# Constants by memset, the identity through ScalarE's queue, and the bias of the incoming state's norms on ScalarE instead of VectorE

### Which function is being tuned?

```python
xn = layernorm(x)                                   # eps 1e-5
q, k, v = xn @ Wq, xn @ Wk, xn @ Wv                 # 4 heads
g = log_sigmoid(xn @ Wgk1 @ Wgk2 + bgk2) / 16
# chunk after chunk: o = q S + inner part;  S = S * exp(sum g) + k' v
o = o * rsqrt(mean(o * o) + 1e-5) * rms_w
attn = (o * silu(xn @ Wg)) @ Wo
# two best of four experts, each two layers with a layernorm behind each
ffn = sum_top2(softmax(scores) * expert_e(xn)) + xn
out = x + attn + ffn
```

### What does the change do?

Three of the four constants that came by DMA are written by VectorE memsets; the fourth (0 to 127) comes late with the other constants. ScalarE's queue fetches the identity. ScalarE runs one Ln on a memset value ahead of its flag read and of the branch. In the norms of the branch, VectorE writes minus mean right behind the statistics, and ScalarE runs Ln, Exp, a multiply of 128x1 and the scaling of the tile one after the other, all in p_nm; ScalarE does nothing in p_st any more.

```diff
 def walk_norms(E):
     for n in range(4):
         E.p_st(ORDER[n])
-        if n:
-            E.p_nm(ORDER[n - 1])
-    E.p_nm(ORDER[3])
+        E.p_nm(ORDER[n])
     E.norms()
...
-    c_cv = con("c_cv", [128, 4], F32)
+    c_cv = con("c_cv", [128, 5], F32)
+    c_ar, s_warm = c_cv[:, 3:4], c_cv[:, 4:5]
...
     class Scalar(Stages):
         def begin(self):
+            e = self.e
+            e.dma_start(out=c_id[:, :], in_=identb).then_inc(d_ca.h, 16)
+            e.wait_ge(*dve.at("cv"))
+            e.activation(out=s_warm, in_=c_cv[:, 2:3], func=ACT.Ln,
+                         bias=c_cv[:, 0:1]).then_inc(*act.up())
             self.flag = flag_of(mybir.EngineType.Activation)
...
-        def p_st(self, c):
-            if c == ORDER[0]:
-                self.e.wait_ge(d_ca.h, CA)
-            self.rstd(s_mvp[:, c, :], s_rsp[:, 0, c:c + 1], "", c)
-
         def p_nm(self, c):
             e = self.e
-            e.wait_ge(*dve.at("nbias", c))
+            r, nb = s_rsp[:, 0, c:c + 1], s_rsp[:, 1, c:c + 1]
+            self.rstd(s_mvp[:, c, :], r, "", c)
+            e.wait_ge(*dve.at("minus mean", c))
+            e.wait_ge(*act.at("rstd", c))
+            e.activation(out=nb, in_=r, func=ACT.Identity, scale=nb).then_inc(*act.up("nbias", c))
+            e.wait_ge(*act.at("nbias", c))
             e.activation(out=p_xtm(c), in_=p_x[ORDER.index(c) % 4][:, :], func=ACT.Identity,
                          scale=s_rsp[:, 0, c:c + 1],
                          bias=s_rsp[:, 1, c:c + 1]).then_inc(*act.up("nrm", c))
...
     class Vector(Stages):
         def begin(self):
             e = self.e
+            for i, x in enumerate((EPS, LN16)):
+                e.memset(c_cv[:, i:i + 1], x)
+            e.memset(c_cv[:, 2:3], 1.0).then_inc(*dve.up("cv"))
             e.memset(s_wgk1[:, NDC * LR:], 0.0)
...
             self.stats((xt[:, 0:512], xt[:, 512:1024]), s_bn[:, n % 4, :], s_mvp[:, c, :], "", c)
-
-        def p_nm(self, c):
-            self.e.wait_ge(*act.at("rstd", c))
-            self.nbias(s_mvp[:, c, :], s_rsp[:, 0, c:c + 1], s_rsp[:, 1, c:c + 1], "nbias", c)
+            self.e.wait_ge(*dve.at("aggr", c))
+            self.e.tensor_scalar(out=s_rsp[:, 1, c:c + 1], in0=s_mvp[:, c, 0:1], scalar1=-1.0,
+                                 scalar2=None, op0=ALU.mult).then_inc(*dve.up("minus mean", c))
...
     class Pool(Stages):
         def begin(self):
             e = self.e
-            for dst, src in ((c_cv[:, :], cvals), (c_id[:, :], identb)):
-                self.load(dst, src, d_ca)
             e.wait_ge(*dve.at("wgk2 zero"))
...
-            for dst, src in ((c_mask[:, :], maskU), (c_ls[:, :], lstrict),
+            for dst, src in ((c_mask[:, :], maskU), (c_ls[:, :], lstrict), (c_ar, cvals),
...
-    cvals = np.zeros((128, 4), np.float32)
-    cvals[:, 0] = EPS
-    cvals[:, 1] = LN16
-    cvals[:, 2] = 1.0
-    cvals[:, 3] = np.arange(128)
+    cvals = np.arange(128, dtype=np.float32).reshape(128, 1)
```

More of the change, by code:

```diff
@@ L650, in emit @@
     resetb = din("resetb", [128, 512], BF16)
-    cvals = din("cvals", [128, 4])
+    cvals = din("cvals", [128, 1])
     tokid = din("tokid", [128, NT], I32)
@@ L829, in emit @@
     d_ca, d_c0, d_c1 = sem("consts_a_in"), sem("consts_0_in"), sem("consts_1_in")
-    CA, C0, C1 = 2 * 16, 4 * 16, 11 * 16
+    CA, C0, C1 = 16, 4 * 16, 12 * 16
     d_x, d_wk, d_wq = sems("xp_in", 4), sems("wk_in", 2), sems("wq_in", 2)
@@ L2144, in lists2 @@
             e.tensor_copy(out=r_sl[:, 0:2, :], in_=r_sf[:, 0:2, :])
-            e.tensor_scalar(out=r_oh[:, :], in0=r_sf[:, 0, :], scalar1=c_cv[:, 3:4], scalar2=None,
+            e.tensor_scalar(out=r_oh[:, :], in0=r_sf[:, 0, :], scalar1=c_ar, scalar2=None,
                             op0=ALU.is_equal)
```

### Where does the old version spend its time?

One profiled execution on the slowest core, in us unless ns is written; L12 is line 12 of the kernel. 1 busy time (PEld: TensorE's weight loads), 2 busy tenths in 40 slices (PEclk: granted clock), 3 DMA queues, 4 the chain that ended last, 5 costly groups with the idle time before them and its releaser, 6 DMA issues.

```text
span 1131.2 us, 19756 instructions; the slowest of 8 cores (1103.7 to 1131.2 us)
## 1 busy us (share of the span) xinstructions
PE 972.4 (86%) x5474; PEld 479.4 (42%) x5474; DVE 634.7 (56%) x1295; ACT 568.0 (50%) x1104; POOL 185.5 (16%) x220
## 2 busy tenths in 40 slices
PE   0755678999878989998999989999969999998982
PEld 0223334444444444444454444444434555553431
DVE  2564755301265258735885479632236887876662
ACT  2666755204454356545745434321226777776672
POOL 4000000200100010101000114233121333232111
PEclk9987899999989999999999999999999999999996
DMA  9317100993432556542752773679995655555253
GB/s 163 100 56 149 38 1 1 209 154 66 86 74 75 66 110 87 94 113 65 139 77 76 116 118 68 192 263 341 363 282 173 103 95 95 103 91 100 39 74 57
DMA packets 50419, 132.08 MB, mean 117 GB/s; under 512 B 6480, under 2 KB 18816, under 8 KB 49760
## 3 DMA queue, kind: packets, MB, share of 16 engines
q0 software_dynamic: 30768, 78.76, 39.0%
q1 hardware_dynamic: 8016, 26.74, 7.2%
q10 hardware_dynamic: 11520, 25.17, 6.6%
HBM read 131.47 MB, written 53.32 MB: 163 GB/s over the span
## 4 chain that ended last, share of the span: by engine, by line
PE 54%; DVE 14%; ACT 11%; issue 11%; DMA 8%; DVEq 1%; ACTq 1%; POOLq 0%; SPq 0%
PE pb L1172 8%; PE pb L1220 7%; PE pb L1307 6%; DMA out<-s_y,s_list 5%; PE pb L1007 5%; PE pb L987 3%; DVE p_L L1811 3%; PE pb L1191 3%; ACT s_hT L1721 3%; PE pb L1344 3%; PE pb L1206 3%; PE pb L1384 3%; DMA out<-s_xr 2%; PE pb L1258 2%; PE pb L1265 2%
## 5 line engine op out<-in xcount | busy, mean ns | idle before, releaser
L1344 PE MATMUL pb<-s_we,s_xgT 128*128 x496 | 117.7, 392 | 9.6 <-issue 6.0
L1384 PE MATMUL pb<-s_we,s_hT 128*128 x496 | 118.7, 383 | 2.3 <-ACT s_rf L1413 2.3
L1220 PE MATMUL pb<-s_wv,s_xnT 128*128 128x512 bf16 x448 | 106.6, 383 | 7.1 <-ACT s_L L1575 4.7
L1172 PE MATMUL pb<-s_wg,s_xnT 128*128 128x512 bf16 x448 | 101.6, 382 | 2.4 <-ACT s_silu L1608 2.3
L1307 PE MATMUL pb<-s_wo,s_ogl 128*128 128x512 bf16 x448 | 101.4, 379 | 1.3 <-DVE s_xr L2238 0.7
L2037 DVE SCALAR_TENSOR_TENSOR s_W<-s_W,s_eb,pb 128x512 bf16<-128x512 bf16 x112 | 78.3, 741 | 41.9 <-PE pb L1265 41.0
L1721 ACT ACTIVATE s_hT<-pb,s_gbs 128x128 bf16<-128x128 bf16 x248 | 92.4, 458 | 4.8 <-PE pb L1371 3.3
L2553 POOL DMA_INDIRECT out<-s_y,s_list x31 | 49.1, 1583 | 191.5 <-DVE s_rf L1765 156.1
L1344 PEld LDWEIGHTS pb<-s_we,s_xgT 128*128 128x128 bf16 x496 | 49.8, 100 | 72.1 <-issue 18.0
L987 PE MATMUL pb<-s_wk,p_xT 128*128 128x512 bf16 x288 | 74.9, 412 | 5.6 <-DVE p_kdT L1832 5.2
L1738 ACT ACTIVATE s_z<-pb,s_rf 128x512 bf16<-128x512 f32 x62 | 44.8, 773 | 54.9 <-DVE s_rf L1765 54.9
(11 more groups left out here) (222 smaller groups left out, 1667.9 us busy)
## 6 DMA issues: line engine op xcount, KB each, us to landing
wb_d<-W POOLq DMA_DIRECT2D x32, 512.0 KB, 12.3
s_we<-wb_d ACTq DMA_DIRECT2D x64, 256.0 KB, 11.2
s_xr<-x_tm ACTq DMA_DIRECT2D x16, 512.0 KB, 7.8
p_x<-xp_tm SPq DMA_DIRECT2D x14, 512.0 KB, 4.6
out<-s_xr SPq DMA_DIRECT2D x14, 512.0 KB, 7.5
s_x<-x_tm POOLq DMA_DIRECT2D x12, 512.0 KB, 6.3
og_d<-s_ogT POOLq DMA_DIRECT2D x12, 512.0 KB, 3.4
s_ogl<-og_d SPq DMA_DIRECT2D x12, 512.0 KB, 9.3
```

The lines of the kernel that those rows point to most:

```text
L1172: t = e.matmul(out=bk[bi], lhsT=s_xnT[(b + 1) % 2][:, dc, i * 128:(i + 1) * 128], rhs=s_wg[:, dc, h * HDV:(h + 1) * HDV], start=(dc == 0), ...
L1220: t = e.matmul(out=bk[bi], lhsT=s_xnT[(b + 1) % 2][:, dc, i * 128:(i + 1) * 128], rhs=s_wv[:, h, dc, :], start=(dc == 0), stop=(dc == NDC ...
L1344: t = e.matmul(out=bk[bi], lhsT=s_xgT[s % 4][:, dc, :], rhs=slots.window(("w", s, hf), s_we[0][dc], 512), start=(dc == 0), stop=(dc == NDC ...
L1384: e.matmul(out=bk[bi], lhsT=s_hT[s % 2][:, dc, :], rhs=slots.window(("w", s, hf), s_we[1][dc], 512), start=(dc == 0), stop=False)
```

### What were the times without the change?

| | |
|---|---|
| times of three runs | 1127.27, 1131.66, 1197.49 us; median 1131.66 |
| the profiled execution | time 1132.83 us; span of its slowest core (core 5) 1131.2 us |
| spans of the odd cores 1, 3, 5, 7 | 1128.4, 1130.5, 1131.2, 1126.3 us |
| spans of the even cores 0, 2, 4, 6 | 1108.4, 1103.7, 1106.5, 1108.5 us |
| busy share of core 5 | TensorE 86%, VectorE 56%, ScalarE 50%, GpSimd 16% |
| core 5, 40 to 200 us: busy | of 160 us: TensorE 108.3, VectorE 100.2, ScalarE 100.1 |

### Faster or slower?

Slower: a run takes 0.64% more time than it did.

The changed kernel takes 1140.51 us, the median of 8 runs (1139.1 to 1142.43), against 1134.9 us for the kernel before in the same comparison: ratio 1.0064, 95% interval 1.0033 to 1.0094. The 1134.9 us take in one run of 1197.49 us in a slower state of the chip, which the ratio leaves out: without it the kernel before has a mean of 1133.2 us over seven runs, against 1140.4 us, so the change costs about 7 us. The result lies above the range that was forecast, 1126 to 1139 us.

What follows compares the result with a forecast made beforehand. The prediction took the odd cores, which run all 18 norms, to set the end. It summed 1131.7 + 0 (start) + 2 (other tiles) - 1 (bias wait) to about 1132.5 us, no change, range 1126 to 1139 us.

Steps and rivals of the forecast that it cites:

- 0 us for the start: Start of an odd core: the saved 1.28 us table load against 1.3 to 1.6 us given back by four tiles, net 0.
- plus 2 us for the other tiles: The other 14 tiles' norms: Ln and Exp come behind the scan's exponentials, 0.5 to 1 us per block, three blocks.
- minus 1 us for a wait that ends: Norms on ScalarE: it no longer waits for VectorE's bias, which was to save 1 us.
- Which cores set the end: The odd cores were said to set the end, some 20 us behind the even ones; only they run all 18 norms.
- The 1.28 us: ScalarE's table load behind VectorE's first statistics on core 3, said to go once the table is loaded ahead.
- the 1.3 to 1.6 us that were forecast: First four tiles on ScalarE: chained norms at 2.05 us a tile against about 1.65 give back this much.
- 0.5 to 1 us in each of three blocks: Later tiles: cost of Ln and Exp moved from p_st to p_nm, behind the scan's exponentials; plus 2 us in all.
- a tile at 0.45 us on ScalarE: The other 14 tiles: ScalarE was said to pay about 0.45 us more for each.
- priced like the Exp, 0.2 us and 0.1 us of wait: ScalarE's new multiply in each tile's norm was said to cost as much as the Exp: 0.2 us plus 0.1 us wait.
- VectorE pays about 0.1 us a tile: The other 14 tiles: VectorE waits for the aggregate before writing minus mean, about 0.1 us more each.
- the strongest way to slower, 1141 us: Warm Ln delays ScalarE's branch by 3 us and all 14 tiles pay 0.45 us on the chain, 6 us more.

### Why was the prediction wrong?

**The main cause.** The change made the kernel 0.6% slower (ratio 1.0064) because it put a multiply of 128x1 on ScalarE into the norms of the incoming state, where the odd cores, which end last, have ScalarE on their path. With that multiply alone kept of the new norms the kernel took 1.0054 times the time before, and the odd cores needed 269.5 us from the first Ln to the matmul behind the incoming state, against 261.0 us with the changed start and the old norms and 272.1 us with the whole change: 8.5 of 11.1 us. Taken out of the changed kernel, the multiply gave back 4.7 us, more than any other part of the change did.

**"No change" was forecast as a sum of three terms: 0 us for the start, plus 2 us for the other tiles, minus 1 us for a wait that ends.** The first two were mis-sized, and the third shows nowhere. The points below follow the prediction's order.

1. *Which cores set the end.* Right: the odd cores' spans grew to 1133.6 to 1138.0 us, and the even ones stayed at 1106.0 to 1111.1 us.

2. *The table load at the start goes, and the longer chain gives as much back: net 0.* The 1.28 us did not go. The warm Ln loads the table at 1.57 us, ahead of the flag and the branch; the Ln in the branch loads it again, at 14.31 us on core 3, behind the first statistics. The load came with each of two Ln's that a branch separates. The Trainium skill, ScalarE activation tables: per-element evaluation and per-set limits, section "Table sets in the compiler and the runtime", says that the back end places the table loads per block; the two loads of 1.28 us in this trace agree. The chain cost more than the 1.3 to 1.6 us that were forecast: from the first Ln to the fourth scaled tile 8.9 us for 7.0 us. So the start's norms cost 1.9 us, and nothing paid for them. With the start changed and the norms as before, the kernel took 1.0003 times the time (0.9984 to 1.0022), so the early Ln and the constants by themselves are worth nothing here.

3. *The other 14 tiles cost 2 us: 0.5 to 1 us in each of three blocks.* This term was the large miss. Those tiles lie in four stretches, each up to ScalarE's copy (p_xT) of the first tile of the next block that the incoming state takes in. On the mean of the odd cores the four took 27.2, 28.8, 41.4 and 38.5 us before and 28.8, 32.0, 44.1 and 40.1 us after: 9.1 us more. The prediction priced a tile at 0.45 us on ScalarE, where it is 0.59 us, and of 14 x 0.45 = 6.3 us put only 2 us on the path; it gave no row for the rest. In the stretch up to the third block's copy ScalarE had no idle time to hide it: before the change it ran without a break from the first exponentials of the scan to the copy (72.30 to 87.95 us on core 3), side by side with VectorE's scans. The chain of waits of core 3 before, in that stretch, goes by the scans on VectorE:

```profile
73.73 2.35 DVE p_L L1811 x2
...
78.14 2.35 DVE p_L L1811 x2
...
82.55 2.35 DVE p_L L1811 x2
...
86.21 0.70 ACT p_E L1468
86.91 1.13 ACT p_xtm L1429
88.04 0.92 ACT p_xT L1440
```

After the change the same stretch of core 3 goes over to ScalarE:

```profile
75.01 2.35 DVE p_L L1817 x2
...
79.64 2.35 DVE p_L L1817 x2
...
82.28 0.30 ACT s_rsp L1431
...
83.81 1.32 ACT p_E L1472 x2
85.13 1.15 ACT p_L L1455 x2
...
88.09 0.30 ACT s_rsp L1431
...
89.63 1.32 ACT p_E L1472 x2
...
94.94 0.30 ACT s_rsp L1431
...
96.47 1.01 ACT p_xT L1444
```

Before, one step of the scan followed the other in 4.41 us and the chain ran through VectorE up to the end of the block. After, the exponentials of one step follow those of the step before in 5.82 us (83.81 to 89.63; 5.23 us before, 72.30 to 77.53), and the chain leaves VectorE at 82 us and stays on ScalarE up to the copy. ScalarE's timeline shows no wait of more than 0.1 us already from 77.98 us on. ScalarE had been loaded as heavily as VectorE: from the first to the fourth pair of exponentials it took 13.29 us (72.30 to 85.59), and VectorE 13.23 us for the same three steps (72.03 to 85.26, from the first s_nb, which the exponentials wait for, to the fourth). After the change ScalarE takes 15.07 us (77.98 to 93.05): the 0.59 us of each of the three tiles in between come out in full. Where ScalarE did wait before the change, part of it hid: ahead of the second block's copy it waited 1.13, 1.55 and 1.98 us on core 3, and four tiles cost 1.6 us on the mean of the odd cores, not 4 x 0.59 = 2.4 us.

The timeline of ScalarE shows these times and what one tile costs. Before, core 3:

```profile
72.30 1.33 ACT L1468 ACTIVATE p_E<-p_L,s_nb 128x512 bf16<-128x512 f32 x2 [0.36 <-DVE s_nb L1825]
...
81.14 0.28 ACT L1413 ACTIVATE s_rsp<-s_mvp,c_cv 128x1 f32<-128x1 f32 x1
81.52 0.20 ACT L1416 ACTIVATE s_rsp<-s_rsp 128x1 f32<-128x1 f32 x1
81.62 1.23 ACT L1429 ACTIVATE p_xtm<-p_x,s_rsp 128x1024 bf16<-128x1024 f32 x1
82.76 1.32 ACT L1468 ACTIVATE p_E<-p_L,s_nb 128x512 bf16<-128x512 f32 x2
...
85.59 1.32 ACT L1468 ACTIVATE p_E<-p_L,s_nb 128x512 bf16<-128x512 f32 x2
```

After, core 3:

```profile
77.98 1.33 ACT L1472 ACTIVATE p_E<-p_L,s_nb 128x512 bf16<-128x512 f32 x2 [1.17 <-DVE s_nb L1831]
...
87.42 0.28 ACT L1417 ACTIVATE s_rsp<-s_mvp,c_cv 128x1 f32<-128x1 f32 x1
87.80 0.20 ACT L1420 ACTIVATE s_rsp<-s_rsp 128x1 f32<-128x1 f32 x1
88.09 0.29 ACT L1431 ACTIVATE s_rsp<-s_rsp 128x1 f32<-128x1 f32 x1
88.48 1.24 ACT L1433 ACTIVATE p_xtm<-p_x,s_rsp 128x1024 bf16<-128x1024 f32 x1
89.63 1.32 ACT L1472 ACTIVATE p_E<-p_L,s_nb 128x512 bf16<-128x512 f32 x2
...
93.05 1.32 ACT L1472 ACTIVATE p_E<-p_L,s_nb 128x512 bf16<-128x512 f32 x2
```

Ln to the end of the tile's turn is 1.62 us before (81.14 to 82.76) and 2.21 us after (87.42 to 89.63), 0.59 us more. Before, the scaling of the tile ahead started 0.10 us behind the Exp, since it did not need it. Now the multiply needs this very Exp and starts 0.29 us behind it, and the scaling needs the multiply and starts 0.39 us behind that. So 0.39 us of the 0.59 us are the multiply with the wait for it, and 0.19 us the wait for the Exp. The multiply was priced like the Exp, 0.2 us and 0.1 us of wait; its 0.29 us is nearer to the Ln's 0.28 us, which also takes an operand per partition. The Trainium skill, ScalarE: Activation LUTs, section "What ACT_TABLE_LOAD costs", gives about 93 ns for each such operand and about 93 ns of overlap between neighbours. This trace agrees with both: 0.29 us with the operand for 0.20 us without, and a start 0.10 us behind that of an Exp of 0.20 us where nothing is waited for.

4. *VectorE pays about 0.1 us a tile for the wait ahead of minus mean.* It pays about twice that, 0.42 us for 0.21 us: the multiplication by -1 waits for the aggregate of its own engine, and 0.42 us pass from the aggregate's start to the scan's, where before the bias started 0.13 us behind the aggregate and the scan 0.08 us behind the bias (77.93, 78.06 and 78.14 us on core 3). With Ln and Exp in their old place on ScalarE and no multiply there, this wait cost 3.4 us (264.4 us from the first Ln to the matmul behind the state, against 261.0 us). With the multiply added it disappears behind ScalarE: 269.0 us with the wait, 269.5 us without.

5. *ScalarE gains 1 us, for it no longer waits for VectorE's bias.* No run shows such a gain. On core 5 the stretch from a block's last exponential to the copy behind it, where one of those waits stood (0.36 us), went from 4.95 to 7.24 us.

**What the single steps give.** They don't add up; the reading of the third block's stretch, where two engines run side by side and the longer one counts, fits that. Taken out of the changed kernel one at a time, the multiply gave back 4.7 us of 272.1 us, the place of Ln and Exp 3.1 us, VectorE's wait 1.6 us. Put alone on top of the changed start, the multiply cost 8.5 us and VectorE's wait 3.4 us. Over all pairs of kernels that differ in one of these steps alone, the multiply is worth 4.6 to 8.5 us, the place of Ln and Exp 1.0 to 3.1 us, and VectorE's wait between -0.5 and 3.4 us. So the multiply is the largest part in each; the single odd cores of one execution lie 0.6 to 4.0 us apart, so the small steps are not clear of that. The place of Ln and Exp alone, on top of the changed start, was not run.

**What the prediction named as the strongest way to slower, 1141 us, came true in its number, by half of its reasons; that the number fits is luck.** It took all 14 tiles to pay their 0.45 us on the path, 6 us, and the warm Ln to hold up ScalarE's branch by 3 us. The first is what happened, at a higher price; the second did not: with the changed start and the old norms the first Ln stood at 14.9 us on the mean of the odd cores, 16.4 us before, where core 5 alone had begun at 20.6 us. What the start added was the 1.9 us of its longer chain.

**What stays open.** The odd cores are 10.3 us later at the matmul behind the incoming state (287.0 for 276.7 us), but their spans are only 6.8 us longer on the mean. Between that matmul and the end, executions differ by some us, and the cause is open: 852.4 us before, 848.9 us after, 850.4 us with the start alone. Why ScalarE of core 5 began its first Ln 5 us late in the profiled execution before is open too; the two constants that it waits for had landed by 9.6 us and VectorE's first statistics were done at 13.9 us.

### What carries over to other kernels?

Where two engines share a stage and run side by side, look at the timeline of both before moving work from one to the other: an engine that runs without a break through a stretch has no idle time there, whatever its share of the span (here 50%), and the small instruction that it takes over can be paid in full, as the 0.59 us a tile were here. Count a small instruction by the time from its start to the next one's start, with the wait for the one ahead, not by its own duration. A warm activation ahead of a branch is worth something only if the trace shows that the load behind the branch is gone.

### What did the runs show of the hardware?

- A table load ahead of a branch did not spare the one in the branch: both took 1.28 us, at 1.57 and 14.31 us, with a Ln each.
- A chain of dependent 128x1 activations costs 0.29 to 0.39 us a link from start to start, 0.10 us from an Exp to an activation that doesn't depend on it.
- On VectorE a 128x1 instruction that waits for the aggregate just ahead starts 0.32 us behind the aggregate's start (76.30 to 76.62); an independent scan started 0.12 us behind it (69.22 to 69.34 on core 3 before).
